# Two experts of eight: running all of them with weights, or only the chosen two by scatter and gather

### Which function is being tuned?

```python
        def step(s, inp):
            c_t, z_t, r_t = inp
            h_tilde = jnp.tanh(c_t + r_t * (u * s))
            s_new = z_t * s + (1.0 - z_t) * h_tilde
            return (s_new, s_new)
        s0 = jnp.zeros((B, D), dtype=x.dtype)
...
        B_, S_, D_ = x.shape
        xt = x.reshape(-1, D_)
        logits = xt @ Wg + bg
        scores = jax.nn.softmax(logits, axis=-1)
        topk_probs, topk_idx = jax.lax.top_k(scores, K)
        h = jnp.einsum('nd,edh->enh', xt, W1) + b1[:, None, :]
        h = jax.nn.gelu(h, approximate=False)
        eo = jnp.einsum('enh,ehd->end', h, W2) + b2[:, None, :]
        eo = jnp.transpose(eo, (1, 0, 2))
        sel = jnp.take_along_axis(eo, topk_idx[:, :, None], axis=1)
        out = jnp.einsum('nk,nkd->nd', topk_probs, sel)
        return out.reshape(B_, S_, D_)
```

### Which lines change?

Experts no longer run on every token. The routing counts (on TensorE, with products of ones) how many tokens chose each expert, and gives each token and choice a row in a list in which every expert's rows start at a new tile of 128; 23 such slots hold any routing of 1,024 tokens. GpSimd scatters the tokens to that list in HBM, 16 indirect transfers of 128 rows; SyncE reads the list back. For each slot it reads the owner's number from SBUF and fetches that expert's weights (512 KB) and its two biases into a ring of three buffers. A slot is four products up with a one-row bias product each, one gelu, four products down and a one-row bias product. Results go to HBM, are gathered by 16 indirect transfers, weighted and added. The weights are first copied within HBM into one packed array. The slots start 112 ticks after the chunk, one each 5 ticks, and the list of ticks ends 285 behind the last step, before 200.

```diff
+        SLOTS = 23
+        GROUPS = (SLOTS + 3) // 4
+        RING, ROW = 3, 2 * H
...
+        ring, bias_ring = sb("ring", [P, RING, ROW]), sb("bias_ring", [1, RING, H + P])
+        xg, xgT = sb("xg", [P, SLOTS, P]), sb("xgT", [P, 2, 4 * P])
+        hid, res = sb("hid", [P, 3, HCH, P]), sb("res", [P, 2, 4, P])
+        back, accs = sb("back", [P, B, 2, P]), sb("accs", [P, B, P])
+
+        pack_d = nc.dram_tensor("re_pack_hbm", [E, P, ROW], F32).ap()
+        xg_d = nc.dram_tensor("re_xg_hbm", [SLOTS * P, P], F32).ap()
+        res_d = [nc.dram_tensor(f"re_res{n}_hbm", [SLOTS * P, P], F32).ap() for n in range(2)]
...
-        def unit(s, behind):
-
-            q = s - P - DELAY - SPU * behind
-            j, m, c = q // P, q % P // SPU, q % SPU
-            return (j, m, c) if 0 <= j < NB else (None, None, None)
+        HALF = 12
+        SPU, DELAY, LAST = 5, 112, 285
+        TICKS = NB * P + LAST
+
+        def due(s, t):
+
+            j, rest = divmod(s - t - P, P)
+            return j if rest == 0 and 0 <= j < NB else None
+
+        def unit(s, t):
+
+            j, q = divmod(s - t - P - DELAY, P)
+            return (j, q // SPU) if 0 <= j < NB and q % SPU == 0 and q // SPU < SLOTS else (None, None)
...
+            sp.dma_start(pack_d[:, :, 0:H], w1_in).then_inc(packed, 16)
+            for c in range(HCH):
+                sp.dma_start(pack_d[:, :, H + c * P:H + c * P + P], w2_in[:, c * P:c * P + P, :]).then_inc(packed, 16)
+            sp.wait_ge(zeroed, N_ZERO)
+            sp.dma_start(xg_d.rearrange("(n p) d -> p n d", p=P), xg[:, :, :]).then_inc(blanked, 16)
+            sp.wait_ge(packed, 16 * (HCH + 1))
+
+            def fetch_slots(i):
+                sp.wait_ge(scattered, 256 * (i + 1))
+                sp.wait_ge(xgT_ps, GROUPS * i)
+                tiles_ = xg_d.rearrange("(n p) d -> p n d", p=P)
+                sp.dma_start(xg[:, 0:HALF, :], tiles_[:, 0:HALF, :]).then_inc(xg_sb[0], 16)
+                sp.dma_start(xg[:, HALF:SLOTS, :], tiles_[:, HALF:SLOTS, :]).then_inc(xg_sb[1], 16)
+
+            def fetch_expert(j, k):
+                M = SLOTS * j + k
+                sp.wait_ge(owned, j + 1)
+                expert = sp.value_load(owner[0:1, j % 2, k:k + 1], min_val=0, max_val=E - 1)
+                sp.wait_ge(down_ps, max(0, M - RING + 1))
+                sp.dma_start(ring[:, M % RING, :], pack_d[bass.ds(expert, 1), :, :].rearrange("e p r -> (e p) r"))\
+                    .then_inc(ring_sb[M % RING], 16)
+                sp.dma_start(bias_ring[:, M % RING, 0:H], b1_in[bass.ds(expert, 1), :]).then_inc(ring_sb[M % RING], 16)
+                sp.dma_start(bias_ring[:, M % RING, H:H + P], b2_in[bass.ds(expert, 1), :]).then_inc(ring_sb[M % RING], 16)
...
+            def store_results(j, k):
+                n = k % 4 + 1
+                sp.wait_ge(res_sb, GROUPS * j + k // 4 + 1)
+                sp.wait_ge(back_sb, 256 * max(0, j - 1))
+                sp.dma_start(res_d[j % 2].rearrange("(n p) d -> p n d", p=P)[:, k - n + 1:k + 1, :],
+                             res[:, (GROUPS * j + k // 4) % 2, 0:n, :]).then_inc(res_out[j % 2], 16)
...
+            for s in range(TICKS):
+                j, k = unit(s, -8)
+                if k is not None:
+                    fetch_expert(j, k)
+                j, k = unit(s, 9)
+                if k is not None and (k % 4 == 3 or k == SLOTS - 1):
+                    store_results(j, k)
+                i = due(s, 90)
+                if i is not None:
+                    fetch_slots(i)
...
+            def scatter(i, n):
+                if n == 0:
+                    pool.wait_ge(slotted, i + 1)
+                    pool.wait_ge(blanked, 16)
+                    for half in range(2):
+                        pool.wait_ge(xg_sb[half], 16 * i)
+                pool.indirect_dma_start(
+                    out=xg_d[:, :], out_offset=bass.IndirectOffsetOnAxis(ap=slots[:, i % 2, n // 2, n % 2:n % 2 + 1], axis=0),
+                    in_=yn[:, n // 2, :], in_offset=None, bounds_check=SLOTS * P - 1, oob_is_err=False)\
+                    .then_inc(scattered, 16)
+
+            def gather(j, n):
+                if n == 0:
+                    pool.wait_ge(res_out[j % 2], 16 * GROUPS * (j // 2 + 1))
+                    pool.wait_ge(acc_sb, j)
+                pool.indirect_dma_start(
+                    out=back[:, n // 2, n % 2, :], out_offset=None, in_=res_d[j % 2][:, :],
+                    in_offset=bass.IndirectOffsetOnAxis(ap=slots[:, j % 2, n // 2, n % 2:n % 2 + 1], axis=0),
+                    bounds_check=SLOTS * P - 1, oob_is_err=False).then_inc(back_sb, 16)
...
-            def up(j, m):
-                M = UNITS * j + m
-                pe.wait_ge(xTs_sb, GB * j + GB)
+            def turn_slots(j, k):
+                n = min(4, SLOTS - k)
+                G = GROUPS * j + k // 4
+                pe.wait_ge(xg_sb[k // HALF], 16 * (j + 1))
+                pe.wait_ge(xgT_sb, max(0, G - 1))
+                for t in range(n):
+                    mm = pe.transpose(ps[:, T_X + G % 2, P * t:P * t + P], xg[:, k + t, :], ident[:, :])
+                mm.then_inc(xgT_ps, 1)
+
+            def up(j, k):
+                M, G = SLOTS * j + k, GROUPS * j + k // 4
+                pe.wait_ge(xgT_sb, G + 1)
+                pe.wait_ge(ring_sb[M % RING], 48 * (M // RING + 1))
+                pe.wait_ge(hid_sb, max(0, M - 1))
                 for c in range(HCH):
-                    pe.wait_ge(hid_sb, max(0, HCH * (M - 1) + c + 1))
-                    pe.matmul(ps[:, T_U + c, :], w1[:, m % E, P * c:P * c + P],
-                              xTs[:, j % 2, 4 * P * (m // E):4 * P * (m // E) + 4 * P], start=True, stop=True)\
-                        .then_inc(up_ps, 1)
-
-            def down(j, m):
-                M = UNITS * j + m
-                pe.wait_ge(hid_sb, HCH * (M + 1))
-                pe.wait_ge(acc_sb, max(0, M - 1))
-                for t in range(4):
-                    for c in range(HCH):
-                        mm = pe.matmul(ps[:, T_D + m % 2, P * t:P * t + P], hid[:, m % 2, c, P * t:P * t + P],
-                                       w2[:, m % E, c, :], start=(c == 0), stop=(c == HCH - 1))
-                mm.then_inc(down_ps, 1)
+                    out = ps[:, T_U + M % 2, P * c:P * c + P]
+                    pe.matmul(out, ring[:, M % RING, P * c:P * c + P], xgT[:, G % 2, P * (k % 4):P * (k % 4) + P],
+                              start=True, stop=False)
+                    mm = pe.matmul(out, bias_ring[0:1, M % RING, P * c:P * c + P], ones[0:1, :], start=False, stop=True)
+                mm.then_inc(up_ps, 1)
+
+            def down(j, k):
+                M, G = SLOTS * j + k, GROUPS * j + k // 4
+                out = ps[:, T_D + G % 2, P * (k % 4):P * (k % 4) + P]
+                pe.wait_ge(hid_sb, M + 1)
+                pe.wait_ge(res_sb, max(0, G - 1))
+                for c in range(HCH):
+                    pe.matmul(out, hid[:, M % 3, c, :], ring[:, M % RING, H + P * c:H + P * c + P],
+                              start=(c == 0), stop=False)
+                pe.matmul(out, ones[0:1, :], bias_ring[0:1, M % RING, H:H + P], start=False, stop=True)\
+                    .then_inc(down_ps, 1)
...
+            def count(i):
+                pe.wait_ge(selected, i + 1)
+                at = T_N + 1
+                rows = sel[:, :, :].rearrange("p t e -> p (t e)")
                 for t in range(B):
-                    mm = pe.transpose(ps[0:E, T_N + t // 4, P * (t % 4):P * (t % 4) + P], wt[:, i % 2, t, :], ident[:, :])
-                mm.then_inc(wtT_ps, 1)
-
-            def biases(i):
-                pe.wait_ge(wtT_sb, i + 1)
-                for t in range(B):
-                    mm = pe.matmul(ps[:, T_N + t // 4, P * (t % 4):P * (t % 4) + P], wtT[:, P * t:P * t + P],
-                                   b2[:, :], start=True, stop=True)
-                mm.then_inc(base_ps, 1)
+                    pe.matmul(ps[:, at, 0:E], ones[:, :], sel[:, t, :], start=(t == 0), stop=(t == B - 1))
+                pe.matmul(ps[:, at, B * E:2 * B * E], earlier[:, :], rows, start=True, stop=False)
+                for t in range(1, B):
+                    mm = pe.matmul(ps[:, at, B * E + E * t:2 * B * E], ones[:, :], rows[:, 0:B * E - E * t],
+                                   start=False, stop=(t == B - 1))
+                mm.then_inc(counted, 1)
...
-                j, m, c = unit(s, 0)
-                if c == 0:
-                    up(j, m)
-                j, m, c = unit(s, 1)
-                if c == 4:
-                    down(j, m)
+                j, k = unit(s, -8)
+                if k is not None and k % 4 == 0:
+                    turn_slots(j, k)
+                j, k = unit(s, 0)
+                if k is not None:
+                    up(j, k)
+                j, k = unit(s, 6)
+                if k is not None:
+                    down(j, k)
...
-            def gelu(j, m, c):
```

(176 more changed lines are left out.)

105 lines of the change are left out of this document (54 added, 51 removed).

### What did one profiled run look like?

One profiled execution on the slowest core, in us unless ns is written; L12 is line 12 of the kernel. 1 busy time (PEld: TensorE's weight loads), 2 busy tenths in 40 slices (PEclk: granted clock), 3 DMA queues, 4 the chain that ended last, 5 costly groups with the idle time before them and its releaser, 6 DMA issues. The chain is left out here.

```text
span 1801.1 us, 35969 instructions
## 1 busy us (share of the span) xinstructions
PE 1498.8 (83%) x12721; PEld 1030.5 (57%) x12785; DVE 1168.4 (65%) x2828; ACT 1036.6 (58%) x2351; POOL 584.6 (32%) x607
## 2 busy tenths in 40 slices
PE   5888848999999797999999795220798999999996
PEld 3666635666666454666666453000565766777775
DVE  3776736888887465888888564568557766664212
ACT  3666627888887235878888432453464664554442
POOL 4677655445544124544544122101001010000000
PEclk9998959999999999999999998655799999999998
DMA  2000010000000000000000002100000000000000
GB/s 57 2 2 2 2 59 1 2 2 2 2 2 2 27 1 14 2 2 2 2 2 2 1 1 65 37 1 0 1 1 1 2 12 1 1 13 1 13 1 12
DMA packets 20317, 15.85 MB, mean 9 GB/s; under 512 B 5850, under 2 KB 17452, under 8 KB 20140
## 3 DMA queue, kind: packets, MB, share of 16 engines
q1 hardware_dynamic: 20140, 13.55, 2.5%
HBM read 11.45 MB, written 2.10 MB: 8 GB/s over the span
## 5 line engine op out<-in xcount | busy, mean ns | idle before, releaser
L609 POOL TENSOR_TENSOR lt_t_sin<-lt_raw,lt_rot 128x512 f32<-128x512 f32 x128 | 160.4, 1274 | 301.3 <-ACT lt_raw L821 289.2
L1275 PEld LDWEIGHTS ps<-re_w,re_hid 128*128 128x128 f32 x2048 | 237.9, 192 | 24.3 <-issue 21.7
L1265 PE MATMUL ps<-re_xTs,re_w 128*128 128x512 f32 x512 | 239.9, 609 | 7.1 <-ACT re_hid L1415 7.0
L1415 ACT ACTIVATE re_hid<-ps,re_b 128x512 f32<-128x512 f32 x256 | 173.0, 678 | 118.6 <-PE ps L1265 118.4
L1275 PE MATMUL ps<-re_w,re_hid 128*128 128x128 f32 x2048 | 239.5, 275 | 0.0
L1420 ACT ACTIVATE re_add<-re_link 128x8 f32<-128x8 f32 x512 | 110.1, 215 | 177.4 <-DVE re_link L1553 173.1
L1553 DVE TENSOR_TENSOR_SCAN re_link<-re_mul,re_add 128x24 f32<-128x24 f32 x512 | 105.7, 206 | 115.1 <-ACT re_add L1420 79.4
L1566 DVE SCALAR_TENSOR_TENSOR re_accs<-ps,re_wt,re_accs 128x128 f32<-128x128 f32 x256 | 83.5, 346 | 116.9 <-PE ps L1275 116.5
L1265 PEld LDWEIGHTS ps<-re_xTs,re_w 128*128 128x128 f32 x512 | 94.0, 195 | 109.6 <-issue 88.2
L618 POOL TENSOR_TENSOR lt_t_cos<-lt_t_cos,lt_t_sin 128x1024 f32<-128x1024 f32 x64 | 151.7, 2371 | 9.2
L849 ACT ACTIVATE lt_prob<-lt_prob 128x512 f32<-128x512 f32 x128 | 80.6, 630 | 101.6 <-DVE lt_prob L981 101.6
(11 more groups left out here) (238 smaller groups left out, 3245.7 us busy)
## 6 DMA issues: line engine op xcount, KB each, us to landing
re_w<-L_ffn_W_dram SPq DMA_DIRECT2D x1, 2048.0 KB, 9.0
out_dram<-X SPq DMA_DIRECT2D x4, 512.0 KB, 3.2
X<-L_attn_x_dram SPq DMA_DIRECT2D x3, 512.0 KB
lt_wqkv<-L_ffn_wqkv_dram SPq DMA_DIRECT2D x2, 768.0 KB, 4.8
lt_w<-L_ffn_w_dram SPq DMA_DIRECT2D x2, 341.0 KB
lt_rot_base<-const_rot_dram SPq DMA_DIRECT2D x1, 512.0 KB, 4.2
lt_wo<-L_ffn_wo_dram SPq DMA_DIRECT2D x2, 256.0 KB, 4.9
X<-L_attn_x_dram SPq DMA_DIRECT2D x1, 384.0 KB, 5.6
```

The lines of the kernel that those rows point to most:

```text
L609: pool.tensor_tensor(t[:, :, :, to], u[:, :, :, frm], r[:, :, to].unsqueeze(2).to_broadcast([P, 2, LH, half]), ALU.mult)\
L1265: pe.matmul(ps[:, T_U + c, :], w1[:, m % E, P * c:P * c + P], xTs[:, j % 2, 4 * P * (m // E):4 * P * (m // E) + 4 * P], start=True, stop=T ...
L1275: mm = pe.matmul(ps[:, T_D + m % 2, P * t:P * t + P], hid[:, m % 2, c, P * t:P * t + P], w2[:, m % E, c, :], start=(c == 0), stop=(c == HC ...
L1415: act.activation(hid[:, m % 2, c, :], ps[:, T_U + c, :], ACT.Gelu, bias=b1[:, m % E, c:c + 1])\
```

### How fast was the old version?

| what | value |
|---|---|
| time, median of 3 runs (lowest to highest) | 1805.54 us (1799.65 to 1805.62) |
| time of the profiled execution | 1802.93 us |
| its span in the profile | 1801.1 us |
| first and last step of the recurrence (start) | 1146.7 and 1618.1 us |
| TensorE busy, share of the span | 83% |
| VectorE, ScalarE, GpSimd busy | 65%, 58%, 32% |
| HBM read and written | 11.45 and 2.10 MB |

### What happened to the run time?

Slower: a run takes 23.5% more time than it did.

| what | value |
|---|---|
| time after, median of 4 runs (lowest to highest) | 2229.38 us (2226.36 to 2229.84) |
| time before, same comparison | 1805.58 us (1799.65 to 1809.56) |
| ratio, with 95% interval | 1.2346 (1.2321 to 1.2371): 23% slower |
| span of the profiled execution after | 2227.9 us |
| last states of the recurrence are turned at | 1798.3 us (1624.6 before) |

The forecast was 1822 us, 1772 to 1880. Nearly all of the difference lies behind 1330 us, where the slots begin.

The account below looks back on a forecast made before the run. It took the recurrence as the bound, ending near 1605 us; a 208 us tail (50 + 23 + 8 + 80 + 27 + 20) gave 1813, and a slot or two at the lower clock 1822 us, range 1772 to 1880.

Parts of the forecast that it names:

- the price of a product: In the slots: a 128-column product costs 0.22 us, so 13 a slot and 23 slots are 67 us a chunk.
- the recurrence becomes the bound: Beside the experts: with TensorE relieved, the recurrence sets the pace at 110 us a chunk and ends near 1605.
- The 9 us that the prediction set aside for the lower clock: In the tail: a slot or two waiting at the lower clock, 0.54, moves the forecast from 1813 to 1822 us.
- the three chunks beside the experts: In the recurrence after the experts start: 118, 125 and 130 us, so that it ends near 1605.
- the 8 to 18 us of extra work: Added to the recurrence's 110 us a chunk: new small operations, gelus between the steps and the wait for the count.
- the 208 forecast: Tail behind the last step, where nothing hides it: 50 + 23 + 8 + 80 + 27 + 20 us, against 176 before.
- the sixteen scatters: In the tail, tokens scattered by indirect transfers: 21 + 2 us.
- the gathers and their last landing: In the tail, results gathered by 16 indirect transfers: 21 + 2 us, as for the scatters.
- The price of a scatter: For each indirect transfer, which no row prices: half of a small transfer's 2.6 us, as they queue.
- the slots wait for a weight buffer: In the tail: the ring of three buffers sets 3.4 us a slot, about 80 us for 23 slots.
- the way from the last step to the first scatter: At the start of the tail, from states to routing: 50 us.
- the way from the last scatter to the first slot: In the tail, the slot read between scatters and slots: 8 us.

### Why was the prediction wrong?

The prediction said 1822 us, 0.9% slower: the recurrence a little sooner, and a longer tail behind it, with TensorE no longer the bound. The kernel took 2229.38 us, and TensorE was the bound nearly everywhere behind the first slot. (A slot is one tile of 128 tokens with one expert; a chunk, 128 steps of the recurrence, has 23 slots, and the kernel four chunks; a tick is the time of one step.)

**The main cause is the one-row bias products.** Five of a slot's thirteen products have one row instead of 128. With them TensorE ran at the 1.2 GHz level for nearly all of the slots, granted clock 0.50 where it was busy for 119.97 of 120 us, each change of height between two products cost extra, and a slot took 8.51 us. With the same five products stretched to 128 rows, 127 of them zeros, the clock was 0.85 to 0.91, products stood 0.22 us apart, and the kernel took 1807.07 us: 422 of the 424 us came back.

**The step that failed** is the price of a product: 0.22 us for one of 128 columns, so 67 us a chunk for 13 products in each of 23 slots. The 0.22 us was read from sixteen products of 128 rows in an unbroken row, at the full clock. It was charged to products of one row that stand between others, at a clock that was taken as given. Measured were 23 x 8.51 = 196 us a chunk. That is more than the 110 us that the recurrence needs, so the next step, that the recurrence becomes the bound, fell with it: the recurrence was carried along by TensorE again and ended at 1798 us, not at 1605. The 9 us that the prediction set aside for the lower clock were for a slot or two, not for all 92.

**A slot's extra 5.6 us are changes of height and a low clock together.** At the low clock, thirteen products of one height would be 13 x 0.43 = 5.6 us instead of 2.9, and ten changes between one row and 128 add 2.9 us. With the order of product and bias product turned in every second pair, so that a slot has six changes, it took 7.33 us at the same clock of 0.50 and the kernel 2130.7 us. For 17 us the changed kernel was granted 0.99 between its slots' one-row products, with a product of 128 rows and 512 columns ahead of each slot; a slot then cost 4.8 us. So the changes would cost 1.9 us a slot without any loss of clock, and the low clock the other 3.7. At 4.8 us, 23 slots would be 110 us a chunk (an estimate), just what the recurrence needs.

**It is not the form of the slots.** With the bias products left out, so that only narrow products with freshly fetched weights remain, the kernel took 1782.73 us, at a clock of 0.82 and 0.83 in the stretches where the recurrence and the slots run together. And the kernel before, with all weights resident, loses its clock too when one-row products are put behind its up products: 2285.1 us at a mean clock of 0.72 to 0.82, against 1998.3 us at 1.00 with the same columns over 128 rows. In the one-row case the products of one and the same unit go from 0.86 to 2.0 us while one-row products alternate with the others, and come back in the sixteen products of full height.

**The rest of the sum came out, in part by luck.** The kernel with 128-row bias products is the one that the prediction described, and it took 1807 us where 1813 to 1822 were forecast. Two errors cancel in that. The recurrence ends at 1578 us in its profile, 27 sooner than the 1605 forecast: the three chunks beside the experts were put at 118, 125 and 130 us, the last above even the 8 to 18 us of extra work that the prediction added to 110. The tail takes 227 us, 19 more than the 208 forecast. Of that, the sixteen scatters take 20 us (21 + 2), 23 slots 84 us (80), the gathers and their last landing 24 us (23), and the end from the weighing 19 us (20). The price of a scatter was half of a small transfer's landing time, which no row bears out: that it came out is luck. That the slots wait for a weight buffer is borne out by a fourth weight buffer, which later saved about 19 us. Longer than forecast were the way from the last step to the first scatter, 59 us against 50, since VectorE first waits for the gathered rows of an earlier chunk, which land at 1585 us, and weighs them, and the way from the last scatter to the first slot, 17 us against 8.

**What the change then is worth.** Taking TensorE's expert work from 112 to about 67 us a chunk (13 products of 0.22 us in 23 slots) gave nothing by itself (1807 against 1805 us), since the longer tail gave it back: the recurrence ended 47 us sooner than in the kernel before (1578 against 1625), and the tail behind it was 51 us longer (227 against 176). It pays once the tail is mended: inner bias in the gelu and outer bias over 128 rows 1786.58 us, the weighing 30 ticks later 1771.96 us, a fourth weight buffer 1753.0 us.

Not settled is why the clock is held down. The runs show with which products it is, and that zeros in 127 rows do not hold it down. But wherever there are one-row products there are also changes of height: whether the one row or the changes hold the clock down, no run tells, as none has one-row products alone. It is open, too, why the changed kernel was granted the high clock for those 17 us and lost it again.

### What carries over to other kernels?

A bias added by a one-row product is not a cheap product: here it cost as much as one of 128 rows (0.43 us at the low clock), TensorE was held at half its clock with it, and each change of height cost 0.2 to 0.3 us more. Give such a row 127 rows of zeros, or put the bias into the activation that follows; and when the price of a product is read from a profile, see that its height, its neighbours and the granted clock are those of the new place. A TensorE that is busy all the time at a clock of 0.50 is a finding in itself: ask which products stand there, not only how many.

### What did the runs show of the hardware?

- A busy TensorE at the low level: 119.97 of 120 us busy, clock 0.50, and over the 850 us with slots 0.50 to 0.58 in stretches of about 100 us. The Trainium skill ("TensorE: Matmul & The Clock Gate", "What's actually happening") says that the clock gate goes by how busy the engine has been recently. As far as busy time in a profile goes, this trace does not agree: with the same columns, the kernel before was granted 1.00 with added products of 128 rows and 0.72 to 0.82 with added products of one row, busy all the time in both; and the changed kernel was granted 0.90 with bias products of 128 rows, where TensorE was busy for 87.73 of 110 us, and 0.50 with those of one row.
- Zeros do for this: 127 rows of zeros beside the one row in use gave a clock of 1.00 in the kernel before.
- A product behind one of another height took 0.29 us longer at the low clock, for 32 rows as for one, and 0.19 us longer at the high one, for one row. At the low clock the weight loads stood still for 0.22 us at each such change, and not between loads of equal height.
- An indirect transfer of 128 rows of 512 bytes held GpSimd for 1.0 us and 0.3 us more until the next; the last gathered rows landed 2.6 us after the issue.
